# An attention stage over sorted edges: two VectorE operations, GpSimd's powers and some small products take other places in the turn

**Profile.** One profiled execution on the slowest core, in us unless ns is written; L12 is line 12 of the kernel. 1 busy time (PEld: TensorE's weight loads), 2 busy tenths in 40 slices (PEclk: granted clock), 3 DMA queues, 4 the chain that ended last, 5 costly groups with the idle time before them and its releaser, 6 DMA issues. The chain is left out here.

```text
span 4147.0 us, 67747 instructions
## 1 busy us (share of the span) xinstructions
PE 3343.0 (81%) x14800; PEld 2281.5 (55%) x14800; DVE 3109.3 (75%) x9150; ACT 2359.3 (57%) x6104; POOL 3131.8 (76%) x3661
## 2 busy tenths in 40 slices
PE   4999999999999999999996878777874000688878
PEld 2666666666666666666664666666663000345544
DVE  5888888888888888888885677777776444566665
ACT  2888877878878787777884555555554222100100
POOL 4888888888888888888885566666663776677776
PEclk8999999999999999999998888888886555777786
DMA  3666666666666666666664455555553766666664
GB/s 120 239 237 242 234 244 228 234 245 236 241 240 237 243 231 246 234 228 245 236 241 148 144 179 167 180 178 172 172 179 138 242 237 230 216 220 215 209 220 140
DMA packets 240794, 877.79 MB, mean 212 GB/s; under 512 B 48873, under 2 KB 52311, under 8 KB 215624
## 3 DMA queue, kind: packets, MB, share of 16 engines
q1 hardware_dynamic: 174504, 725.17, 48.6%
q0 software_dynamic: 66208, 151.80, 12.0%
HBM read 312.04 MB, written 568.52 MB: 212 GB/s over the span
## 5 line engine op out<-in xcount | busy, mean ns | idle before, releaser
L788 PE MATMUL ps_y<-w_ya,h0t 128*128 128x256 f32 x3136 | 788.9, 395 | 0.0
L766 PE MATMUL ps_z<-h1t,w 128*128 128x512 f32 x1568 | 705.4, 592 | 0.0
L788 PEld LDWEIGHTS ps_y<-w_ya,h0t 128*128 128x128 f32 x3136 | 568.3, 191 | 152.6 <-issue 90.0
L699 ACT ACTIVATE n<-x,nb,r 128x256 f32<-128x256 f32 x784 | 406.5, 589 | 261.3 <-DVE nb L541 261.3
L553 DVE SCALAR_TENSOR_TENSOR x<-ps_y,ry,nd 128x256 f32<-128x256 f32 x784 | 325.2, 477 | 274.7 <-POOL ry L621 272.3
L653 POOL TENSOR_TENSOR nd<-xg,beta_b 128x512 f32<-128x512 f32 x392 | 490.9, 1274 | 46.5 <-DMA xg<-in_x 46.5
L716 ACT ACTIVATE nd<-xg,nb,r 128x256 f32<-128x256 f32 x784 | 406.9, 590 | 142.4 <-DVE nb L561 142.3
L766 PEld LDWEIGHTS ps_z<-h1t,w 128*128 128x128 f32 x1568 | 282.6, 190 | 281.2 <-issue 281.2
L621 POOL TENSOR_TENSOR r<-ve,neg_half 128x4 f32<-128x4 f32 x392 | 403.1, 1028 | 30.7
L1363 PE MATMUL ps_de<-w_all,ht 128*128 128x256 f32 x784 | 274.8, 527 | 165.7 <-ACT msg L1281 165.7
L1742 ACT ACTIVATE ut<-h2ps_t 128x512 f32<-128x512 f32 x100 | 57.2, 596 | 531.5 <-PE h2ps_t L1761 531.5
(11 more groups left out here) (290 smaller groups left out, 7988.4 us busy)
## 6 DMA issues: line engine op xcount, KB each, us to landing
nodes<-nd SPq DMA_DIRECT2D x196, 1024.0 KB, 4.1
xg<-in_x SPq DMA_DIRECT2D x196, 512.0 KB, 6.5
rows<-n SPq DMA_DIRECT2D x196, 512.0 KB, 4.9
out_x<-og SPq DMA_DIRECT2D x196, 512.0 KB, 6.6
partial<-acc SPq DMA_DIRECT2D x49, 544.0 KB
x_slots<-x1e SPq DMA_DIRECT2D x49, 512.0 KB, 2.6
rows<-n1e SPq DMA_DIRECT2D x49, 512.0 KB, 4.6
h1own<-rows SPq DMA_DIRECT2D x49, 512.0 KB, 4.9
```

Source lines behind the costliest of these rows:

```text
L699: last = nc.scalar.activation(n1[c][:, t, 0:D], x1[c][:, t, :], ACT.Relu, bias=nb1[c % 2][:, t:t + 1], scale=r1[c % 2][:, t:t + 1])
L766: last = nc.tensor.matmul(ps_z[m][:], w_12[:, k, m * P:(m + 1) * P], h1t[c % 2][:, k, :, :].rearrange("p t n -> p (t n)"), start=k == 0, s ...
L788: last = nc.tensor.matmul(o, h0t[c % 2][:, h * HT + t, k, :], w_sum[:, k, :], start=False, stop=t == HT - 1 and k == K - 1)
```

**Old kernel.**

- median of 3 runs: 4147.61 us
- profiled execution, own time: 4148.68 us
- its span in the profile: 4147.0 us
- 2400 to 3050 us, inside the stage: turns in it: 36
- GpSimd waits there for `vy` before `rye`: 149.7 us
- VectorE waits there for gathered rows before `diff`: 138.3 us
- TensorE waits there for messages before `ps_de`: 126.0 us
- TensorE busy, 2700 to 2800 us: 78.66 us of 100, granted clock 0.86
- VectorE busy, 2700 to 2800 us: 76.52 us of 100
- GpSimd busy, 2700 to 2800 us: 65.01 us of 100

**Task.**

```python
h = relu(layernorm(x))
hw = (h @ W).reshape(n, H, C)                       # H = 4 heads, C = 64
e = leaky_relu(al_src[src] + al_dst[dst], 0.2)      # src, dst with a loop edge for every node
ee = exp(e - segment_max(e, dst)[dst])
out = segment_sum(hw[src] * (ee / (segment_sum(ee, dst)[dst] + 1e-16)), dst)
y = out + bias_gat + h @ W_res + b_res
x = x + gamma * (y - mean(y)) * rsqrt(var(y) + 1e-5) + beta
n = relu(layernorm(x))                              # goes into the GCN layer
```

**Change tried.** GpSimd issues its gathers one after the other from the start of the turn, with the target block of a chunk ahead of its source block; the power of `vx` is taken after two of the eight, and belongs to group i-5 where it was i-4 at the turn's end; the power of `vy` is taken after five. On VectorE the two small products of deviations (`nby`, then `rxd` and `nbx`) come after the softmax denominators and the head's carry; `ye` comes ahead of the moments of x1; and the gamma product `xge` and the add that forms `x1e` come ahead of the statistics of y and of `diff`, where they stood behind them.

```diff
@@ -1013,30 +1013,45 @@
 
                     copy_stage(0, 0)
 
-                    def gather(q, b, c, fix_one):
-                        if not fix_one:
-                            nc.gpsimd.indirect_dma_start(
-                                hs[q][:, c, :], None, halves,
-                                bass.IndirectOffsetOnAxis(stage[q][:, 4 * c:4 * c + 1], 0)).then_inc(hs_got[q], 16)
+                    def gather_source(q, c):
+                        nc.gpsimd.indirect_dma_start(
+                            hs[q][:, c, :], None, halves,
+                            bass.IndirectOffsetOnAxis(stage[q][:, 4 * c:4 * c + 1], 0)).then_inc(hs_got[q], 16)
+
+                    def gather_node(q, b, c):
                         nc.gpsimd.indirect_dma_start(
                             nd[b][:, c, :, :].rearrange("p n d -> p (n d)"), None, nodes,
                             bass.IndirectOffsetOnAxis(stage[q][:, 4 * c + 1:4 * c + 2], 0)).then_inc(nd_got[b], 16)
 
                     def step(i, b):
-                        if runs(i, 3, S + 1):
-                            g, q = i - 3, (b - 3) % 2
-                            pool.wait_ge(vy_ready, g + 1)
-                            after(pool, yn_ready, g - 1)
-                            nc.gpsimd.tensor_tensor(ry[q][:], vy[q][:], neg_half[:, 0:Q], ALU.pow).then_inc(ry_ready, 1)
+                        q = b % 2
+                        fix_one = isinstance(i, int) and i == S
                         if runs(i, 0, S + 1):
-                            q = b % 2
-                            fix_one = isinstance(i, int) and i == S
                             pool.wait_ge(staged, i + 1)
                             after(pool, x1_ready, i - U + 1)
                             after(pool, diff_ready, i - 1)
                             passed(pool)
-                            for c in range(1 if fix_one else Q):
-                                gather(q, b, c, fix_one)
+                            gather_node(q, b, 0)
+                        if runs(i, 0, S):
+                            gather_source(q, 0)
+                        if runs(i, 5, S + 1):
+                            g, r = i - 5, (b - 5) % 2
+                            pool.wait_ge(vx_ready, g + 1)
+                            after(pool, nbx_ready, g - 1)
+                            nc.gpsimd.tensor_tensor(rx[r][:], vx[r][:], neg_half[:, 0:Q], ALU.pow).then_inc(rx_ready, 1)
+                        if runs(i, 0, S):
+                            gather_node(q, b, 1)
+                            gather_source(q, 1)
+                            gather_node(q, b, 2)
+                        if runs(i, 3, S + 1):
+                            g, r = i - 3, (b - 3) % 2
+                            pool.wait_ge(vy_ready, g + 1)
+                            after(pool, yn_ready, g - 1)
+                            nc.gpsimd.tensor_tensor(ry[r][:], vy[r][:], neg_half[:, 0:Q], ALU.pow).then_inc(ry_ready, 1)
+                        if runs(i, 0, S):
+                            gather_source(q, 2)
+                            gather_node(q, b, 3)
+                            gather_source(q, 3)
                         if not isinstance(i, int) or i < S:
                             if not isinstance(i, int) or i >= 1:
                                 pool.wait_ge(hs_got[(b - 1) % 2], 64 * (b_count(i, b, 1, 2) + 1))
@@ -1045,15 +1060,10 @@
                             copy_stage(i + 1, (b + 1) % 2)
                         if isinstance(i, int) and i == S + 2:
                             pool.wait_ge(fix_zero, 1)
-                            for q in range(2):
-                                pool.wait_ge(acc_sent[q], 16 * ((S + 1 - q) // 2))
+                            for r in range(2):
+                                pool.wait_ge(acc_sent[r], 16 * ((S + 1 - r) // 2))
                             nc.gpsimd.indirect_dma_start(fix[:], None, partial, bass.IndirectOffsetOnAxis(end_index[:, 0:1], 0),
                                                          bounds_check=EP - 1, oob_is_err=False).then_inc(fix_got, 16)
-                        if runs(i, 4, S + 1):
-                            g, q = i - 4, (b - 4) % 2
-                            pool.wait_ge(vx_ready, g + 1)
-                            after(pool, nbx_ready, g - 1)
-                            nc.gpsimd.tensor_tensor(rx[q][:], vx[q][:], neg_half[:, 0:Q], ALU.pow).then_inc(rx_ready, 1)
 
                     stages(pool, S, LAGE, step)
 
@@ -1169,6 +1179,15 @@
                     def step(i, b):
                         if runs(i, 2, S):
                             softmax(i - 2, (b - 2) % 2)
+                        if runs(i, 2, S):
+                            g, q = i - 2, (b - 2) % 2
+                            denominator(g, q)
+                            after(dve, acc_ready, Q * g)
+                            nc.vector.tensor_tensor(by_head(head[:]), by_head(acc[1 - q][:, Q - 1, 0:D]),
+                                                    wt[q][:, 1, :, 0].unsqueeze(2).broadcast_to([P, H, HC]), ALU.mult
+                                                    ).then_inc(head_ready, 1)
+                            if not isinstance(g, int) or g >= 2:
+                                dve.wait_ge(acc_sent[q], 16 * b_count(i, b, 2, 2))
                         if runs(i, 3, S + 1):
                             g, q = i - 3, (b - 3) % 2
                             dve.wait_ge(ry_ready, g + 1)
@@ -1183,15 +1202,6 @@
                             dve.wait_ge(rxd_ready, g + 1)
                             nc.vector.scalar_tensor_tensor(nbx[q][:], mvx[q][:, :, 0], -1.0, rxd[q][:], ALU.mult, ALU.mult
                                                            ).then_inc(nbx_ready, 1)
-                        if runs(i, 2, S):
-                            g, q = i - 2, (b - 2) % 2
-                            denominator(g, q)
-                            after(dve, acc_ready, Q * g)
-                            nc.vector.tensor_tensor(by_head(head[:]), by_head(acc[1 - q][:, Q - 1, 0:D]),
-                                                    wt[q][:, 1, :, 0].unsqueeze(2).broadcast_to([P, H, HC]), ALU.mult
-                                                    ).then_inc(head_ready, 1)
-                            if not isinstance(g, int) or g >= 2:
-                                dve.wait_ge(acc_sent[q], 16 * b_count(i, b, 2, 2))
                         for c in range(Q):
                             if runs(i, 4, S + 1):
                                 if c == 0:
@@ -1209,6 +1219,11 @@
                                 acc[q][:, :, 0:D].rearrange("p q (h c) -> p q h c", h=H),
                                 rden[:].rearrange("p h q -> p q h").unsqueeze(3).broadcast_to([P, Q, H, HC]),
                                 ALU.mult).then_inc(an_ready, 1)
+                        if runs(i, 2, S):
+                            g, q = i - 2, (b - 2) % 2
+                            dve.wait_ge(an_ready, g + 1)
+                            after(dve, yn_ready, g - 1)
+                            nc.vector.tensor_tensor(ye[q][:], ps_y[:, :, 0:D], an[:], ALU.add).then_inc(y_ready, 1)
                         if runs(i, 4, S + 1):
                             g, q = i - 4, (b - 4) % 2
                             dve.wait_ge(x1_stats, Q * (g + 1))
@@ -1216,18 +1231,26 @@
                             for c in range(Q):
                                 last = nc.vector.bn_aggr(mvx[q][:, c, :], bsx[:, c, :])
                             last.then_inc(x1_moments, 1)
-                        if runs(i, 2, S):
-                            g, q = i - 2, (b - 2) % 2
-                            dve.wait_ge(an_ready, g + 1)
-                            after(dve, yn_ready, g - 1)
-                            nc.vector.tensor_tensor(ye[q][:], ps_y[:, :, 0:D], an[:], ALU.add).then_inc(y_ready, 1)
-                        if isinstance(i, int) and i == S + 2:
-                            fix_up()
                         if runs(i, 4, S + 1):
                             g, q = i - 4, (b - 4) % 2
                             dve.wait_ge(x1_moments, g + 1)
                             after(dve, rx_ready, g - 1)
                             nc.vector.tensor_scalar(vx[q][:], mvx[q][:, :, 1], EPS, None, ALU.add).then_inc(vx_ready, 1)
+                        if runs(i, 3, S + 1):
+                            g, q = i - 3, (b - 3) % 2
+                            dve.wait_ge(yn_ready, g + 1)
+                            nc.vector.tensor_tensor(xg[:], yn[:], gamma_b[:].unsqueeze(1).broadcast_to([P, Q, D]), ALU.mult
+                                                    ).then_inc(xg_ready, 1)
+                        if runs(i, 3, S + 1):
+                            g, o = i - 3, (b - 3) % U
+                            dve.wait_ge(xg_ready, g + 1)
+                            after(dve, n1_ready, g - U + 1)
+                            if not isinstance(g, int) or g >= U:
```

(18 more changed lines are left out.)

**Predicted.** A ring through GpSimd was taken to set 49 turns of 18.4 us; once opened, TensorE's ring of 17.0 to 18.0 us would bound them. Taking 17.4 gains 49 us: 4099 us, between 4065 and 4129.

**After the run.** Slower: a run takes 2.0% more time than it did.

The changed kernel takes 4225.45 us (median of 4 runs, 4218.76 to 4232.83) against 4145.48 us of the kernel before beside it: a ratio of 1.0195 with a 95% interval of 1.0171 to 1.0219. It is slower by 80 us. The profiled execution spans 4217.0 us, 70 us more than before. The stage of the change holds all of it: from the first to the last softmax before, 2284.8 to 3151.4, are 866.6 us, and after, 2281.9 to 3222.3, are 940.4 us.

What follows compares the result with a forecast made beforehand.

Steps and rivals of the forecast that it cites:

- gathers no longer stand behind the power of vy: GpSimd in the attention stage: gathers freed from the power of vy, so its own 14.3 us runs ahead of diff.
- a way to the other side: Small products ahead of the message sums make ye some 0.5 us later: 25 us lost, 4172 us; slower given 0.09.
- TensorE's ring: TensorE with ScalarE, from turning to turning: 18.0 us, or 17.0 with a shorter pause and product.
- The exponential's wait of 1.1 us for VectorE: ScalarE's exponential waited 1.11 us because gamma product and x1 add delayed VectorE's softmax; that wait should go.
- the ring through the power of vy: GpSimd, from first gather through diff and vy to the power: sets the old turn of about 18.4 us; the change opens it.
- The forecast of 49 us of gain: Attention stage: turn taken as 17.4 us, a gain of 1.0 us in each of 49 turns.

**Why the prediction was wrong.**

The forecast was 4099 us, faster. The kernel took 4225 us, 80 us more than the kernel before and 126 us more than the forecast. **Two causes account for it: of the 126 us, 71 come from a ring that the new order closes through GpSimd's power of vy, and 52 from the place at which VectorE's loop begins.** The other 4 us are how far the kernel without both stayed above the forecast. Neither cause alone explains the outcome. With only the loop put back to its old place the changed kernel took 4173.7 us, still 26 us more than the kernel before; with the power also taken three gathers earlier it took 4102.9 us, 1.03% under the kernel before (interval 0.83 to 1.23%). The early power with the loop left at its new place was not run, so how the two add up the other way round is not shown.

**The ring, 71 us.** Here a step of the forecast failed: that gathers no longer stand behind the power of vy, so that GpSimd's work runs ahead freely and the next ring is TensorE's. The gathers do not stand behind vy any more, but the first gather of a turn also waits until x1 of an older group is formed, since that frees its buffer. That wait was in the old code too. It did not show there because x1 was formed while the power of vy ran: in these two rows of the kernel before, x1e ends at 2717.13 and the power at 2717.99 us.

```profile
2715.90 1.23 DVE L1266 TENSOR_TENSOR x1e<-xge,ndg 128x1024 f32<-128x1024 f32 x1
...
2716.02 1.97 POOL L1030 TENSOR_TENSOR rye<-vy,neg_half 128x4 f32<-128x4 f32 x1 [4.11 <-DVE vy L1259]
```

With the power of vy behind five gathers, the wait for x1 closed a new ring: x1, five gathers and the power of vx, the power of vy, `nby`, the message sums that follow `nby` on VectorE, `ye`, x1. It took 18.0 us, where the old turn took 18.2 on average. With the loop at its old place, TensorE waited for `ye` in 24 of the 35 turns between 2400 and 3050 us, 1.2 us each; and in three turns, where GpSimd came 2 us late, it waited 1.9 to 3.0 us and then ran the node part at the lower granted clock, turns of 25 us. With the power after two gathers `nby` no longer waits for it nor TensorE for `ye`, and the turns take 17.1 us. The forecast did name a way to the other side, `ye` later behind the small products, by 0.5 us; but `ye` came late because `nby` waited for GpSimd. That its 4172 us lie next to the 4173.7 measured with the loop put back is chance: 22 of those 26 us are the three long turns.

**The place of VectorE's loop, 52 us.** The forecast had no term for this; it put it at nothing. The new order let some waits merge, so that VectorE's loop in this stage begins three instructions earlier. From then on VectorE stood idle 8.6 to 9.1 us at each of the loop's nine jumps back (79.7 us in all), and 45 more packets came over the instruction queue (109 for 64). With three idle memsets ahead of the loop, which set it back to the old place, the pauses and the packets were gone and the time fell from 4225.5 to 4173.7 us. The opposite test agrees: the old order with three memsets fewer ahead of the loop took 4171.3 us for 4147.7, with nine pauses and the same 45 packets. The Trainium skill, in "Runtime: NRT & Kernel Launch", section "Instruction fetch mechanics", says that a taken branch whose target is not among the pages held waits for a DMA fetch; the pauses and the packets at the jumps agree with it, two of the five packets of a round starting inside the pause looked at. It gives most engines room for 512 instructions, and neither loop is that long (310 and 313), so length alone does not explain the pause; which boundary the three instructions cross was not settled.

**What held.** TensorE's ring is the next one, with a floor of 17.0 us: with the power early and no pauses the turn is 17.1 us. The exponential's wait of 1.1 us for VectorE went away as forecast, but for the turns with a pause. That the ring through the power of vy set the old turn fits the result, but no run opened it alone: all kernels that lack it have the other moves of the change too. The forecast of 49 us of gain belongs to a kernel that has neither the pauses nor the power behind five gathers; there the gain was 45 us. That it came so close is in part luck: the forecast went from turns of 18.4 to 17.4 us, and the stage's mean went from 18.05 (866.6 us for 48 turns) to 17.12 us, so both ends were 0.3 us too long.

**What to carry to other kernels.**

Opening a ring is worth what the next ring leaves: list every wait of the engine that is set free, the ones that never showed in the old trace too, and follow each round once with the new order's durations. Look at the instruction count ahead of and in each hardware loop when a reorder changes how waits merge: idle time with cause "issue" once per loop round, together with more instruction packets, is a question of the loop's place, and a few idle instructions ahead of the loop test it. A small operation that sits between issues of gathers sets when its reader can go on, so place it by its reader and not by its input.

**What the runs showed of the hardware that was not expected.**

- Three instructions' difference in the place of a loop brought 5 instruction packets of 8 KB in each round of it, and at each jump back a VectorE pause of 8.6 to 9.1 us with one order of the turn and of 5.9 us with the other.
- A pause costs less than it lasts: nine of 5.9 us cost 24 us of run time (2.6 each), and nine of about 8.9 us cost 52 (5.8 each), as the turn behind a pause is shorter (15.9 to 16.7 us).
- GpSimd came to its first gather some 2 us later than usual three times in the stage, eleven turns apart, with no releaser shown: at 2738.99, 2958.50 and 3177.08 us in the changed kernel, and as often with the loop put back and with the early power. In the kernel before, single gathers began 1.35 to 1.44 us after the end of the one ahead, where 0.3 is usual, at 2502.46, 2702.08 and 2902.19 us. What holds it there is open.
